# Gated stage of a decoder kernel: output products four units behind, rings of five buffers, low parts and VectorE's steps placed anew

**Profiler page.** One profiled execution on the slowest core, in us unless ns is written; L12 is line 12 of the kernel. 1 busy time (PEld: TensorE's weight loads), 2 busy tenths in 40 slices (PEclk: granted clock), 3 DMA queues, 4 the chain that ended last, 5 costly groups with the idle time before them and its releaser, 6 DMA issues. The chain is left out here.

```text
span 1244.8 us, 26265 instructions
## 1 busy us (share of the span) xinstructions
PE 1107.6 (89%) x9170; PEld 835.1 (67%) x9170; DVE 998.2 (80%) x2545; ACT 692.9 (56%) x1350; POOL 477.3 (38%) x437
## 2 busy tenths in 40 slices
PE   4898988888988689999999999899779999999996
PEld 2566766666666466667666776667557777777774
DVE  2678898889889688888888888887548988989886
ACT  2467677767667435454445544445435566665664
POOL 1122232222223246565665665556412223232332
PEclk8789899999899889999999999999979999999998
DMA  4445554554464143333333333332054554455541
GB/s 123 131 129 170 154 156 140 169 151 144 151 176 136 39 147 105 107 100 95 104 95 100 101 116 121 107 102 88 11 132 131 137 132 134 133 137 140 131 135 26
DMA packets 121268, 150.47 MB, mean 121 GB/s; under 512 B 31792, under 2 KB 74672, under 8 KB 121136
## 3 DMA queue, kind: packets, MB, share of 16 engines
q1 hardware_dynamic: 121136, 148.79, 41.7%
HBM read 113.80 MB, written 34.93 MB: 119 GB/s over the span
## 5 line engine op out<-in xcount | busy, mean ns | idle before, releaser
L951 POOL TENSOR_TENSOR hl<-hg,hh 128x512 fp32r<-128x512 f32 x176 | 236.9, 1354 | 190.2 <-ACT hh L1089 189.3
L1089 ACT CAST hh<-hg 128x512 fp32r<-128x512 f32 x256 | 157.1, 619 | 212.9 <-DVE hg L1182 212.5
L1182 DVE SCALAR_TENSOR_TENSOR hg<-psH,gs 128x512 f32<-128x512 f32 x256 | 173.1, 681 | 47.4 <-PE psH L1053 43.0
L1520 ACT ACTIVATE sg<-psgate 128x512 f32<-128x512 f32 x144 | 85.7, 595 | 89.1 <-PE psup L1481 88.4
L1060 PE MATMUL psOut<-hh,Wouth 128*128 128x512 f32 x256 | 110.6, 432 | 27.1 <-POOL hl L951 13.3
L1460 POOL TENSOR_TENSOR hl<-hg,hh 128x512 fp32r<-128x512 f32 x48 | 66.6, 1387 | 166.7 <-ACT hh L1527 164.8
L1566 DVE TENSOR_TENSOR tu<-sg,cwb 128x512 f32<-128x512 f32 x128 | 93.8, 733 | 43.8 <-issue 24.9
L581 ACT COPY PT<-psP 128x512 f32<-128x512 f32 x128 | 74.7, 584 | 94.7 <-PE psP L476 94.6
L1527 ACT CAST hh<-hg 128x512 fp32r<-128x512 f32 x144 | 88.6, 615 | 33.8 <-DVE hg L1569 33.8
L1051 PE MATMUL psH<-XTh,Winh 128*128 128x512 f32 x256 | 106.7, 417 | 0.0
L1053 PE MATMUL psH<-XTh,Winl 128*128 128x512 f32 x256 | 101.6, 397 | 0.0
(11 more groups left out here) (225 smaller groups left out, 2562.7 us busy)
## 6 DMA issues: line engine op xcount, KB each, us to landing
gs<-gate_rows SPq DMA_DIRECT2D x128, 256.0 KB, 4.1
cwb<-cw_rows SPq DMA_DIRECT2D x256, 128.0 KB, 3.1
KS<-k_parts SPq DMA_DIRECT2D x64, 200.0 KB, 4.3
QS<-q_parts SPq DMA_DIRECT2D x64, 128.0 KB, 2.9
xr<-x_rows SPq DMA_DIRECT2D x32, 256.0 KB, 2.9
k_parts<-khi SPq DMA_DIRECT2D x32, 200.0 KB, 2.3
k_parts<-klo SPq DMA_DIRECT2D x32, 200.0 KB, 2.3
x_rows<-x2s SPq DMA_DIRECT2D x17, 256.0 KB, 2.0
```

Of the source, the lines that this page charges most:

```text
L951: pool.tensor_tensor(hl[:, u % 4], hg[:, u % 4], hh[:, u % 4].bitcast(F32), ALU.subtract).then_inc(lo_made["gpsimd"], 1)
L1089: act.copy(hh[:, u % 4], hg[:, u % 4]).then_inc(hi_made, 1)
L1182: stt(hg[:, u % 4], psH[g % HELD][:], 0.0, gs[:, u // 2], ALU.max, ALU.mult).then_inc(gated, 1)
```

**Timings so far.**

- time, median of 3 (lowest to highest): 1245.42 us (1242.15 to 1245.88)
- the profiled execution: time, span: 1246.55 us, 1244.8 us
- TensorE granted clock, mean over the span: 0.963
- busy, share of the span: PE, PEld, DVE, ACT, POOL: 89%, 67%, 80%, 56%, 38%
- gated stage, 438 to 896 us: busy us of PE, PEld, DVE, ACT, POOL: 418.21, 314.31, 373.07, 219.27, 274.18
- granted clock in that stretch: 0.93 in the first 29 us, then 1.00

**Computes.**

```python
def _L0_xattn_ref(x, weights, ensembles, proj_in, proj_out):
    h = relu(einsum('edi,bsi->bsed', proj_in, x))        # 8 experts, 256 hidden each
    o = einsum('eid,bsed->bsei', proj_out, h)
    onehot = one_hot(ensembles, E)                       # 64 picks a token
    gate = einsum('bks,bkse->bse', weights, onehot)
    return einsum('bsei,bse->bsi', o, gate)
x = layernorm(x + attention(x))
x = layernorm(x + _L0_xattn_ref(x, ctx_512, itok, proj_in, proj_out))
# of the third part, the gated stage already makes probs = softmax(xf @ Wr), top 2
x = layernorm(x + ffn(x))
```

**Patch.** Four things change together in the gated stage. The output matmuls come four units behind the projection and not three (LAG1), and hg, hh and hl are rings of five (RING1), with the waits on them to match; PSUM is as before. GpSimd makes the low parts of 13 units of a chunk, VectorE those of units 6, 9 and 15. VectorE's masks come in pairs at four units of a chunk, and each sum over four experts becomes two sums over two. The steps of the residual, the statistics and the routing move by up to two units, as do GpSimd's and ScalarE's parts in them; the last two routing results reuse the tile GT in place of one of their own.

```diff
--- before.py
+++ after.py
@@ -763,20 +763,21 @@
 E1, HID1 = 8, 256
 U1 = E1 * HID1 // P
 E2, F2 = 16, 64
-LAG1 = 3
-POOL1 = (0, 1, 2, 4, 5, 6, 8, 9, 11, 12, 14)
-GATED = Plan([[], [], [], ["F oT"], [], [], [], [], [], ["A gc", "F xT"], [], ["F rt"], [], [], [], []],
+LAG1 = 4
+RING1 = 5
+POOL1 = (0, 1, 2, 3, 4, 5, 7, 8, 10, 11, 12, 13, 14)
+GATED = Plan([[], [], [], [], ["F oT"], [], [], [], [], ["A gc", "F xT"], [], ["F rt"], [], [], [], []],
              {(-1, 5): ["A g0"], (NCH - 1, 9): ["A gc"], (NCH - 1, 15): ["F cT"], (NCH, 15): ["F cT"],
               (0, 1): ["L mT"], (0, 7): ["L sel"], (0, 10): ["L aT"], (0, 12): ["L y"], (1, 5): ["L x1T"]})
 LAST_STEPS = {(2, 1): "measures", (3, 1): "round 0", (4, 1): "round 1", (5, 1): "round 2", (6, 1): "round 3",
               (6, 2): "choice", (8, 1): "take", (9, 1): "divide", (9, 2): "mix", (13, 1): "residual", (14, 1): "variance"}
 HELD = 3
 HALF = E1 // 2
-MASKS = {0: HALF, 1: HALF + 1, 2: HALF + 2, 3: HALF + 3, 9: 0, 10: 1, 11: 2, 14: 3}
-FIRST_MASKS = {0: 0, 1: 1, 2: 2, 3: 3, 5: HALF, 6: HALF + 1, 7: HALF + 2, 8: HALF + 3}
-TOTALS = {6: 1, 15: 0}
-FIRST_TOTALS = {4: 0, 8: 1}
-PICKS = E1 + 2
+MASKS = {1: (HALF, HALF + 1), 2: (HALF + 2, HALF + 3), 8: (0, 1), 9: (2, 3)}
+FIRST_MASKS = {0: (0, 1), 1: (2, 3), 4: (HALF, HALF + 1), 5: (HALF + 2, HALF + 3)}
+TOTALS = {3: (1, 0), 4: (1, 1), 11: (0, 0), 14: (0, 1)}
+FIRST_TOTALS = {2: (0, 0), 3: (0, 1), 6: (1, 0), 7: (1, 1)}
+PICKS = E1 + 4
 PIECE = 4
 
 
@@ -802,9 +803,9 @@
         GT = sb("GT", [E1 + E2, CW])
         freeing = sb("freeing2", [1, 1])
         gs = sb("gs", [P, E1, CW])
-        hg = sb("hg", [P, 4, CW])
+        hg = sb("hg", [P, RING1, CW])
         xr = sb("xr", [P, 2, TC, D])
-        hh, hl = sb("hh", [P, 4, CW], F32R), sb("hl", [P, 4, CW], F32R)
+        hh, hl = sb("hh", [P, RING1, CW], F32R), sb("hl", [P, RING1, CW], F32R)
         oT = sb("oT", [P, CW])
         y, x2s = sb("y2", [P, TC, D]), sb("x2s", [P, TC, D])
         stats, mv = sb("stats2", [P, TC, 6]), sb("mv2", [P, TC, 2])
@@ -816,7 +817,6 @@
         pr0, pr1 = sb("pr0", [P, TC, E2 + 6]), sb("pr1", [P, TC, E2 + 6])
         mx8 = sb("mx8b", [P, TC, 8])
         cw = GC[:, :, E1:E1 + E2]
-        cwT = sb("cwT", [E2, CW])
         top0, top1 = sb("last_top0", [P, L + NSENT]), sb("last_top1", [P, L + NSENT])
         lmx8 = sb("last_mx8", [P, 8])
         chosen, selT = sb("last_chosen", [P, L]), sb("last_selT", [P, TC * H])
@@ -876,7 +876,7 @@
             def store_choice(c):
                 b, n = GATED.at(c, "F cT")
                 sp.wait_ge(emptied[b], n)
-                sp.dma_start(k.cw_rows[:, c - 1], cwT[:]).then_inc(cw_stored, 16)
+                sp.dma_start(k.cw_rows[:, c - 1], GT[0:E2]).then_inc(cw_stored, 16)
 
             def store_rows(c, first, last):
 
@@ -946,9 +946,10 @@
             def body(c, par, scores, prepare, finish):
                 for u in range(U1):
                     if scores and u in POOL1:
-                        wait(pool, added, U1 * c + u - 3)
+                        n = (U1 * c + u) % RING1
+                        wait(pool, added, U1 * c + u - RING1 + 1)
                         pool.wait_ge(hi_made, U1 * c + u + 1)
-                        pool.tensor_tensor(hl[:, u % 4], hg[:, u % 4], hh[:, u % 4].bitcast(F32), ALU.subtract
+                        pool.tensor_tensor(hl[:, n], hg[:, n], hh[:, n].bitcast(F32), ALU.subtract
                                            ).then_inc(lo_made["gpsimd"], 1)
                     if (c, u) == (0, 15):
                         pool.wait_ge(last_var, 2)
@@ -959,12 +960,12 @@
                         pool.wait_ge(last_hi, 1)
                         pool.tensor_tensor(XTl[:, LAST], x2T[:], XTh[:, LAST].bitcast(F32), ALU.subtract
                                            ).then_inc(last_lo, 1)
-                    if u == 5 and finish:
+                    if u == 6 and finish:
                         pool.wait_ge(var_made, 2 * c)
                         pool.tensor_tensor(rstd[:], vare[:], k.minus_half[:, 0:TC, :], ALU.pow).then_inc(rstd_made, 1)
                         pool.wait_ge(rstd_made, c)
                         pool.tensor_tensor(shift[:], nmean[:], rstd[:], ALU.mult).then_inc(shift_made, 1)
-                    if u == 9 and finish:
+                    if u == 11 and finish:
                         chunk = bass.ds((c - 1) * CW, CW)
                         pool.wait_ge(xh_kept, c)
                         pool.tensor_tensor(XTl[:, chunk], x2T[:], XTh[:, chunk].bitcast(F32), ALU.subtract
@@ -1015,7 +1016,7 @@
                         for t in range(TC):
                             last = pe.transpose(bank[:, P * t:P * t + P], x2s[:, t], ident[:])
                     elif name == "A g0":
-                        pe.wait_ge(masked, HALF + 1)
+                        pe.wait_ge(masked, HALF + 2)
                         for t in range(TC):
                             last = pe.transpose(bank[0:HALF, P * t:P * t + P], GC[:, t, 0:HALF], ident[:])
                     elif name == "A gc":
@@ -1056,7 +1057,7 @@
 
                     v, o = (u - LAG1) % U1, psO[par if u >= LAG1 else prv]
                     low_done(pe, c if u >= LAG1 else c - 1, v)
-                    n = v % 4
+                    n = (U1 * c + u - LAG1) % RING1
                     pe.matmul(o[:], Woh[:, v], hh[:, n], start=(v == 0), stop=False)
                     pe.matmul(o[:], Wol[:, v], hh[:, n], start=False, stop=False)
                     pe.matmul(o[:], Woh[:, v], hl[:, n], start=False, stop=(v == U1 - 1)).then_inc(added, 1)
@@ -1085,8 +1086,8 @@
 
                     g = U1 * c + u
                     act.wait_ge(gated, g + 1)
-                    wait(act, added, g - 3)
-                    act.copy(hh[:, u % 4], hg[:, u % 4]).then_inc(hi_made, 1)
+                    wait(act, added, g - RING1 + 1)
+                    act.copy(hh[:, g % RING1], hg[:, g % RING1]).then_inc(hi_made, 1)
 
                 for u in range(U1):
                     if u == LAG1 and finish:
@@ -1118,12 +1119,12 @@
                             last = act.activation(x2s[:, t], y[:, t], ACT.Identity, scale=rstd[:, t],
                                                   bias=shift[:, t])
                         last.then_inc(x2_made, 1)
-                    if (u == 8 and c + 2 < NCH) or (c, u) == (-1, 0):
+                    if (u == 7 and c + 2 < NCH) or (c, u) == (-1, 0):
                         m = c + 2 if u else c + 1
                         act.wait_ge(gates_loaded[m % 2], 2 * loads_of(m, m % 2))
-                        wait(act, masked, PICKS * m)
+                        wait(act, masked, PICKS * m - 2)
                         act.copy(idsP[:], ids[:, m % 2]).then_inc(ids_made, 1)
-                    if (c, u) == (-1, 6):
+                    if (c, u) == (-1, 5):
                         bank, done = copied("A g0")
                         act.copy(GT[0:HALF], bank[0:HALF]).then_inc(done, 1)
                     if u == 10 and c < NCH:
@@ -1149,9 +1151,8 @@
                         act.activation(lg[:], lg[:], ACT.Exp).then_inc(raised, 1)
                     if u == 15 and c >= NCH - 1:
                         bank, done = copied("F cT")
-                        if c == NCH:
-                            act.wait_ge(cw_stored, 16 * NCH - 16)
-                        act.copy(cwT[:], bank[0:E2]).then_inc(done, 1)
+                        act.wait_ge(cw_stored, 16 * (c - 1))
+                        act.copy(GT[0:E2], bank[0:E2]).then_inc(done, 1)
 
             run_bodies(act, body)
 
@@ -1174,19 +1175,20 @@
                     g = U1 * c + u
                     if u % 2 == 0:
                         dve.wait_ge(spread[u // 2], 16 * (c + 1))
-                    if u >= 4:
-                        low_done(dve, c, u - 4)
+                    if u >= RING1:
+                        low_done(dve, c, u - RING1)
                     else:
-                        low_done(dve, c - 1, u - 4 + U1)
+                        low_done(dve, c - 1, u - RING1 + U1)
                     dve.wait_ge(hidden, g + 1)
-                    stt(hg[:, u % 4], psH[g % HELD][:], 0.0, gs[:, u // 2], ALU.max, ALU.mult).then_inc(gated, 1)
+                    stt(hg[:, g % RING1], psH[g % HELD][:], 0.0, gs[:, u // 2], ALU.max, ALU.mult).then_inc(gated, 1)
 
                 def low(u):
 
                     g = U1 * c + u
-                    wait(dve, added, g - 3)
+                    n = g % RING1
+                    wait(dve, added, g - RING1 + 1)
                     dve.wait_ge(hi_made, g + 1)
-                    tt(hl[:, u % 4], hg[:, u % 4], hh[:, u % 4].bitcast(F32), ALU.subtract
+                    tt(hl[:, n], hg[:, n], hh[:, n].bitcast(F32), ALU.subtract
                        ).then_inc(lo_made["vector"], 1)
 
 
@@ -1195,17 +1197,19 @@
 
                     dve.wait_ge(ids_made, m + 1)
                     done = PICKS * m
```

(41 more changed lines are left out.)

**Outcome.** Faster: a run takes 3.3% less time than it did.

The changed kernel takes 1203.45 us (median, 1202.7 to 1207.78) where the kernel before takes 1245.65 us in the same comparison: a ratio of 0.967, 95% interval 0.9636 to 0.9703, or 42 us less. Its profiled execution has a span of 1206.0 us.

A forecast was written before the change was run, and what follows sets the result against it. In the gated stage no engine is full; TensorE loses time because low parts come late. Waits fall 32 us, about 2 us return as stalls and drain: 30 us net, so 1215 us, range 1197 to 1233 us.

The forecast's parts named there:

- about 25.2 us: Gated stage, per chunk: 16 units of 1.40 us (22.4 us) plus transposes could take 25.2 us against 28.6.
- The 2.8 us of transposes: TensorE's transposes in each chunk of the gated stage, put at about 2.8 us by the author's own estimate.
- the fourth unit of lag: Output matmuls: each low part gets 1.40 us more, longer than nearly every wait (longest 1.3 and 1.6 us).
- half of the waits: TensorE before the output matmuls: half of 60.4 us goes, 32 us with a part of the transposes' wait.
- The two low parts given to GpSimd: Per chunk: VectorE 1.7 us less, GpSimd 2.7 us more, off the path if low parts arrive within the lag.
- Masks, sums and moved steps: VectorE, gated stage: split sums give back perhaps 0.2 us a chunk, off the path; no term for moved steps.
- About 2 us were expected back: Gated stage: about 2 us return as stalls behind GpSimd's longer runs and one unit more to drain.
- The strongest way to the other side: GpSimd's normed-chunk low part (about 1.3 us) delays the next: 2 us a chunk returns, 1248 us; chance of slower 0.05.

**Why the prediction was right in its number and wrong in its reason.**

The forecast was 1215 us, range 1197 to 1233, and the changed kernel takes 1203.45 us: faster, inside the range, but 42 us faster and not 30.

**What bounds the stage: right.** It said that TensorE loses time to waits and not VectorE or GpSimd to a full load, and that a chunk could come down to about 25.2 us. The chunks went from 28.10 to 25.62 us, and to 25.42 us in the kernel with the lag taken back. The 2.8 us of transposes in that sum were an estimate; a chunk of 25.42 us less 16 units of 1.40 us and 0.7 us of the matmuls' own waits leaves 2.3 us.

**What removes the waits: wrong.** It said that the fourth unit of lag hides low parts that come late by less than one unit of 1.40 us, and counted half of the waits as the gain. With lag four put alone into the kernel before, the waits before the output products did fall, from 57.8 to 1.5 us, and the kernel took 1260.84 us, 1.5% more. With lag three put back into the changed kernel it took 1198.66 us and kept the whole gain. The step that failed is the tacit one that a late low part is the only thing TensorE waits for. The lag also finishes the output a unit later, and behind it the residual, the variance, the root and x2s, whose transposes stand at a fixed unit of TensorE's program: with the lag alone the waits at the two transposes went from 15.7 to 60.0 us. That the time fell into the range all the same was luck: the step that was to bring the gain costs time, and what brings it was counted as costs.

**The two low parts given to GpSimd: wrong.** They were called off the path, 1.7 us a chunk less on VectorE and 2.7 us more on GpSimd. With the old placement of the low parts put back alone (GpSimd 11 units, VectorE units 3, 7, 10, 13 and 15), the changed kernel took 1241.45 us, 38 of the 42 us; at lag three the same line cost 37 us (1235.50 against 1198.66). Where the low parts stand is the main cause of the measured outcome, together with the steps that were moved with it: the changed kernel frees GpSimd at the unit in which the variance comes ready, and takes from VectorE the low part that needs ScalarE while ScalarE waits for GpSimd. Each chunk has a chain across four engines: variance on VectorE, root and shift on GpSimd, x2s on ScalarE, transposes on TensorE, and each engine's program holds unit work behind its step. With the old placement the root starts 1.5 us after the variance, behind a low part of 1.29 us; ScalarE stands for 2.71 us with the next high part behind it; VectorE stands for 3.05 us for that high part; TensorE for 2.43 us. In the changed kernel the root starts 0.08 us after the variance, and ScalarE's and TensorE's waits are 1.30 and 1.01 us. With only units 6 and 7 of the old placement exchanged, at the old count of 11, the changed kernel took 1216.27 us (ratio 0.9717 to 0.986, so 9 us either way): about 25 of the 38 us came back. The rest goes with two units fewer on VectorE and with the places of the others, which no run parts.

The queues are what makes this chain. The Trainium skill, "PSUM — Partial Sum Buffer", section "Engine vs sequencer instructions", says that "ScalarE/VectorE/GpSimdE queues are strict FIFO"; by that rule the trace agrees, since GpSimd took the 1.29 us low part first although it became ready 0.2 us after the variance, and VectorE's later gates stood behind the one low part that had to wait for 3.05 us.

**Masks, sums and moved steps: missed.** The prediction gave masks and sums 0.2 us a chunk of cost and the moved steps nothing. With the masks and sums as before the changed kernel took 1219.71 us, so they are worth about 16 us there. The parts don't add up one by one: in the kernel before, the new placement alone brought 6 us, the exchange of units 6 and 7 nothing, and placement with masks and sums nothing that can be told from zero (0.9975 to 1.0001). There the root still stood behind the low part of unit 5, and VectorE still had the routing in one run at units 12 and 13. Around that run two gates of VectorE start 2.8 us apart where a unit takes 1.40 us, and the low parts behind them come late: with placement, masks and sums in the kernel before, 30.0 of 35.8 us of waits before the products in 14 chunks lie at units 13 and 14, and in the kernel before itself 28.6 of 54.4 us at units 13 to 15. The changed kernel spreads the routing over units 12 to 15; its gates there start 1.4 to 1.6 us apart, and no product waits. So there are two causes of waiting and a part of the change for each. With the moved steps, masks and sums but the old placement, at lag three, the products waited 6.5 us and the transposes of x2s 39.4 us, and the kernel took 1235.50 us; with the new placement alone in the kernel before, the products waited 32.5 us and it took 1237.85 us; with both, at lag three, it took 1198.66 us. What the placement does is shown by runs of one line. What the moved steps do is read from the traces, since no run moved them alone.

**The size.** Half of the 60.4 us of waits before the products was expected to go; all of it went. About 2 us were expected back behind GpSimd's longer runs; none came at the products, and what came instead is 14.9 us before the transposes of x2s. The strongest way to the other side, low parts made late by that of the normed chunk, did not show: in the kernel before with placement, masks and sums GpSimd stopped there for 11.3 us in 15 chunks, and in the chunk that was read out the next product that waited came 8 us later, behind VectorE's routing.

Open: the moved steps were not tried one by one or alone, so how their share parts between the residual, the low part of the normed chunk and the routing isn't known. The rings of five were in every variant of the changed kernel; waits for a free entry of the rings of four were 2.7 us in the kernel before with placement, masks and sums, which argues against them and doesn't rule them out. The lag alone costs 15 us, and the matmuls' own waits in 15 chunks grew by 15.9 us with it (30.7 and 19.2 us at the transposes against 34.0 us in all before); why the wait before the transposes of the output grew with it, from 15.2 to 25.3 us of the weight loads, isn't shown.

**What to carry to other kernels.**

When four engines run fixed programs around one chain, look for the instruction that stands ahead of each step of the chain and for the one that is caught behind it; what a piece of work stands in front of can matter more than who does it. Look also at the pace of the instruction that feeds all the others: a run of small steps between two of them can make the next units late. A deeper pipeline can empty the wait that the profile names and still cost time, because all that follows its last product starts later: take the lag out of a change and run the rest before giving it the credit. Parts of a schedule must be tested inside the new schedule as well as in the old one, since here one line was worth 38 us in one and 6 us in the other.

**What the runs showed of the hardware.**

VectorE's low part of 512 columns took 1.57 us, against a median of 0.68, where it began inside a GpSimd instruction that reads and writes the same kind of tiles (kernel before):

```profile
658.55 1.29 POOL L970 TENSOR_TENSOR XTl<-x2T,XTh 128x512 fp32r<-128x512 f32 x1
...
658.82 1.57 DVE L1189 TENSOR_TENSOR hl<-hg,hh 128x512 fp32r<-128x512 f32 x1
```

It ended 0.55 us after GpSimd's did. Once a chunk this is most of what lifts the mean from 0.68 to 0.85 us in the kernel before; in the changed kernel the mean is 0.70 us. It is 0.68 us with the old placement put back into the changed kernel, so the moved steps end this meeting, and it isn't part of the 38 us that the placement is worth. The Trainium skill, "SBUF — State Buffer", section "🔬 SBUF: two separate sides", calls the port pair of the two engines an exclusive lock for the whole instruction, for a VectorE instruction with two SBUF inputs against a GpSimd one; by that rule the VectorE instruction would run its 0.68 us only once GpSimd was done at 659.84, and end at 660.5; it ended at 660.39, so the trace agrees to about 0.1 us. The two low parts fewer on VectorE are 1.4 us a chunk; such a meeting more or less is 0.9 us.

A second meeting came with the new placement in the kernel before, with and without the paired masks. VectorE's last step of the routing (GC<-pr, 128x64) took 1.07 us (median of 15) where it takes 0.23 us in the kernel before and in the changed one; with the masks it began 0.3 us into a GpSimd low part of 1.29 us and ended 0.08 us after it. That is 0.84 us a chunk more in the very run of VectorE behind which the low parts come late, and so perhaps a part of why the placement brought only 6 us there; it was not isolated.
